# Edge stage of a graph network: row statistics from the head of the batch to its middle, normal rows to its end

### What does this kernel compute?

```python
h = jnp.maximum(_layernorm(x, axis=-1), 0.0)
# first layer: 8 heads of 32, edges sorted by dst
Q, K, V = (h @ W.T + b for each of q, k, v).reshape(-1, 8, 32)
scores = jnp.einsum('ehd,egd->ehg', Q[src], K[tgt]) * scale
attn = jax.nn.softmax(scores, axis=-1)
msg = jnp.einsum('ehg,egd->ehd', attn, V[tgt]).reshape(-1, 256)
out_e = (msg + edge_emb[edge_types]) @ Wo.T + bo
x = x + jax.ops.segment_sum(out_e, src, num_segments=50000)
# second layer: relational, with relu(agg + h2 @ self_loop_weight + bias)
```

### What does the change do?

On VectorE, edge_moments(i+2) (8 bn_stats, 8 bn_aggr) goes from ahead of scores_first(i) to behind turn_values(i), and edge_normal(i+2) (the negative mean times 1/deviation, 4 normalised source tiles) from there to behind turn_attention(i), ahead of queries(i+1). On ACT, edge_scales(i+2) goes from the head of the body to behind turned_sources(i+1), and edge_normal(i+2) (4 normalised target tiles) from ahead of turned_sources(i+1) to behind attention_blocks(i), ahead of values(i+1). TensorE, GpSimd and the transfers keep their order; no instruction is added or taken away.

```diff
@@ VectorE, softmax(b, u) @@
                 turn_values(b)
                 if exists(b + 2):
-                    edge_normal(b + 2, u)
+                    edge_moments(b + 2, u)
                 dve.wait_ge(ex_ready, b + 1)
@@ VectorE, body(i, u) @@
-                if exists(i + 2):
-                    edge_moments(i + 2, u)
                 if exists(i):
                     scores_first(i)
                 if exists(i):
                     softmax(i, u)
                 if exists(i):
                     turn_attention(i)
+                if exists(i + 2):
+                    edge_normal(i + 2, u)
                 if exists(i + 1):
                     queries(i + 1)
@@ ACT, body(i, u) @@
-                if exists(i + 2):
-                    edge_scales(i + 2, u)
                 if exists(i + 1):
                     turned_targets(i + 1)
...
                 if exists(i - 2):
                     edge_out(i - 2)
-                if exists(i + 2):
-                    edge_normal(i + 2, u)
                 if exists(i + 1):
                     turned_sources(i + 1)
+                if exists(i + 2):
+                    edge_scales(i + 2, u)
                 if exists(i - 2):
                     tile_sums(i - 2, u)
                 if exists(i + 1):
                     keys_by_block(i + 1)
                 if exists(i):
                     attention_blocks(i)
+                if exists(i + 2):
+                    edge_normal(i + 2, u)
                 if exists(i + 1):
                     values(i + 1)
```

### What did one profiled run look like?

How to read it: one execution, slowest core, us unless ns; L and a number is a source line. 1 busy time by engine, 2 the same in 40 slices (tenths; PEclk the granted TensorE clock), 3 DMA queues, 4 the chain that set the end, 5 groups by cost and what they waited for, 6 DMA issues and landing times. The chain is left out here.

```text
span 3611.3 us, 114421 instructions
## 1 busy us (share of the span) xinstructions
PE 2825.8 (78%) x41360; PEld 2037.8 (56%) x41360; DVE 2939.8 (81%) x8021; ACT 2685.4 (74%) x6427; POOL 2567.6 (71%) x2030
## 2 busy tenths in 40 slices
PE   0788888888888888888888477778777788875766
PEld 0577777777777777777776234444443444433665
DVE  3688888888888888887887388888888888886998
ACT  0788888888788888787887277777777777775776
POOL 3477777777777777777775478888888887886332
PEclk9899999999999999999999699999999999998788
DMA  8344444444444444444443233333333333332787
GB/s 270 109 82 81 84 82 82 81 85 81 78 85 81 82 83 85 78 81 80 79 84 70 71 41 41 41 41 41 41 41 41 41 40 40 41 41 32 258 289 264
DMA packets 356425, 311.15 MB, mean 86 GB/s; under 512 B 61724, under 2 KB 315441, under 8 KB 355736
## 3 DMA queue, kind: packets, MB, share of 16 engines
q0 software_dynamic: 150528, 128.58, 25.4%
q1 hardware_dynamic: 201774, 154.36, 14.0%
q10 hardware_dynamic: 4074, 27.62, 2.3%
HBM read 156.06 MB, written 128.47 MB: 79 GB/s over the span
## 5 line engine op out<-in xcount | busy, mean ns | idle before, releaser
L462 POOL DMA_INDIRECT hg<-in_x,g_idx x784 | 807.5, 1030 | 319.6 <-issue 232.4
L1515 PE MATMUL psum<-w_rel,hTs 128*128 128x512 f32 x784 | 412.2, 652 | 147.8 <-DVE own_sc L967 106.9
L528 POOL DMA_INDIRECT hg<-x,g_idx x392 | 391.7, 999 | 129.5 <-issue 129.5
L1515 PE MATMUL psum<-w_rel,hTd 128*128 128x512 f32 x784 | 393.9, 626 | 103.8 <-DVE own_sc L967 74.8
L1156 ACT COPY k_blk<-psum 32x1024 f32<-32x1024 f32 x392 | 393.6, 1004 | 37.2 <-PE psum L1349 23.1
L1143 ACT COPY a_blk<-a_turned 32x1024 f32<-32x1024 f32 x392 | 409.0, 1043 | 9.5
L485 POOL DMA_INDIRECT x<-summed_b,s_idx_b x196 | 322.2, 1644 | 130.0 <-DVE s_idx_b L839 56.6
L485 POOL DMA_INDIRECT x<-summed,s_idx x196 | 320.1, 1633 | 121.9 <-issue 79.2
L545 POOL DMA_INDIRECT agg<-summed_b,s_idx_b x196 | 318.3, 1624 | 73.1 <-issue 58.4
L545 POOL DMA_INDIRECT agg<-summed,s_idx x196 | 315.2, 1608 | 77.2 <-issue 57.9
L722 DVE BATCH_NORM_STATS2 row_stats_of<-hg 128x6 f32<-128x128 f32 x784 | 161.2, 279 | 212.5 <-DMA hg<-in_x,g_idx 183.3
(11 more groups left out here) (206 smaller groups left out, 8102.9 us busy)
## 6 DMA issues: line engine op xcount, KB each, us to landing
m_dense<-m_strip SPq DMA_DIRECT2D x1568, 32.0 KB
agg<-b_self SPq DMA_DIRECT2D x98, 256.0 KB
x<-in_x ACTq DMA_DIRECT2D x10, 2500.0 KB, 46.5
hg<-in_x,g_idx POOLq DMA_INDIRECT x784
k_blk<-x SPq DMA_DIRECT2D x28, 448.0 KB, 3.9
a_blk<-x SPq DMA_DIRECT2D x28, 448.0 KB, 3.8
hg<-x,g_idx POOLq DMA_INDIRECT x392, 2.6
own_sc<-agg SPq DMA_DIRECT2D x14, 448.0 KB, 4.7
```

The source lines that it names most:

```text
L462: nc.gpsimd.indirect_dma_start(hg[:, 2 * J * u + s, :], None, x, bass.IndirectOffsetOnAxis(ap=g_idx[:, 2 * J * u + s:2 * J * u + s + 1], a ...
L528: nc.gpsimd.indirect_dma_start(hg[:, J * q + j, :], None, x1, bass.IndirectOffsetOnAxis(ap=g_idx[:, J * q + j:J * q + j + 1], axis=0)).the ...
L1515: last = nc.tensor.matmul(y[:, 512 * a:512 * (a + 1)], r_T[u][:, P * j:P * (j + 1)], w_rel[:, 4 * a:4 * (a + 1), :].rearrange("p r o -> p ...
```

### What were the times without the change?

| | |
|---|---|
| median of 3 runs | 3595.8 us |
| the profiled execution | 3613.1 us, span 3611.3 us |
| TensorE busy | 2825.8 us (78%) |
| VectorE busy | 2939.8 us (81%) |
| ACT busy | 2685.4 us (74%) |
| GpSimd busy | 2567.6 us (71%) |
| busy from 200 to 1800 us: TensorE, VectorE, ACT, GpSimd | 1368.79, 1335.84, 1315.16, 1234.30 us |
| granted TensorE clock from 200 to 1800 us | 0.99 |

### Faster or slower?

Run time went up by 8.0%.

The changed kernel took 3887.1 us (median of 4 runs, 3872.2 to 3894.8) against 3596.8 us before (median of 4); the ratio is 1.080 with a 95% interval of 1.077 to 1.083. That is 290 us more, where 137 us more was forecast. The profiled execution has a span of 3883.3 us.

A forecast was written before the change was run, and what follows sets the result against it. The prediction took a loop over ACT and TensorE (a_blk copies, messages to keys, k_blk copies) to set the batch, no engine being full; +2.5 - 1.13 = about +1.4 us a batch, times 98 = +137 us: 3733 us, range 3675 to 3775.

The forecast's parts named there:

- The main cause: ACT and TensorE, edge stage: a_blk, normal rows, turn and messages run one after the other; net about +1.4 us a batch.
- The step that failed: TensorE's turn of the normal target rows, charged at 0.66 us, as when it ran inside the wait for a_blk.
- The term for the order: ACT and TensorE: normal rows 1.65 us, turn 0.66 us, hand-overs about 0.2 us ahead of the messages; +2.5 us a batch.
- The gain: TensorE's out_e wait ahead of the turned sources goes, as statistics no longer precede scores on VectorE; at most -1.13 us a batch.
- The strongest way to the other side: TensorE's turn stays hidden as ACT and VectorE run ahead; only 1.13 us a batch seen, 111 us less, 3485 us; little weight.

### Why was the prediction right in direction and wrong in size?

**The main cause: half foreseen.** The change made the kernel 290 us slower (3887.1 us against 3596.8) by two effects of one move. On ACT the normal target rows now stand behind a_blk, the four copies of attention weights that TensorE's messages need; and TensorE turns these rows ahead of the messages. So the turn waits for the rows and holds up the messages, which costs about 105 us, and in that wait TensorE's granted clock falls, which costs about 186 us. The first effect is what the prediction said. With the turn placed behind the messages on TensorE, and everything else of the change kept, the kernel took 3595.1 us, as before the change. With the one move of ACT's normal target rows, and nothing else of the change, it took 3889.3 us. So that one move, met by a turn that is queued ahead of the messages, makes the whole loss; moving the statistics, the scales and the source rows adds nothing to it.

**The step that failed: durations taken at the old clock.** The prediction's sum charged the turn at 0.66 us and left the messages at 1.95 us, both read where TensorE ran at 2.4 GHz, and had no term for what a longer standstill does. The new wait, 3.5 us in the mean, comes in every batch. In a batch cut from the trace the granted clock fell in it from 1.00 to 0.50, and the turn then took 1.12 us and the messages 3.64 us, 2.15 us more than at the old clock; in other batches the slow stretch was shorter. Over all 98 batches the messages took 321.9 us instead of 193.0, the turn 103.7 instead of 64.7, and the products of edge_out (those with wo), which follow the messages, 370.4 instead of 346.8: together 191.5 us, or 2.0 us a batch. With three needless wide products in that wait, which kept the clock at 1.00, the kernel took 3701.3 us: the clock is 186 of the 290 us. The remaining 105 us (3701.3 - 3596.8) is what the order costs at full clock.

**The term for the order, a little too high.** Forecast were +2.5 us a batch for normal rows, turn and hand-overs, and -1.13 us for a wait of TensorE further down the loop that would go, so about +1.4 us. In the kernel with the wide products, at full clock, the messages start 2.31 us behind the end of a_blk (1025.03 - 1022.72) instead of 0.09, so +2.2 us. The batch takes 19.93 us against 19.05, +0.88 us, so waits further down the loop took up 2.22 - 0.88 = 1.34 us. Both terms were off in the same direction, and without the clock the forecast of 137 us would have been 32 us too high (137 - 105). Over 98 batches 0.88 us makes 86 us. The batch of 19.05 us is read from a profiled execution of the kernel before that took 3613.1 us, 16 us above the median; between the two profiled executions the difference of the spans is 3700.9 - 3611.3 = 89.6 us, which the 86 us nearly explain. The excess of 32 us brought the forecast nearer to the measured 290 us, which was luck.

**The gain, real as an offset, its cause not settled.** The prediction said that TensorE's wait for out_e (the copy of the edges' outputs on ACT, 1.13 us a batch) would go because the statistics leave the head of VectorE's batch. The wait went. But it went as well when the statistics stayed at the head and only ACT's normal target rows moved, as a longer batch takes it up; and it went with the turn behind the messages, where the batch was 18.8 us and so no longer than before. Either is enough. In the changed kernel the moved statistics were worth nothing: 3887.1 us with them, 3889.3 us without. VectorE's wait for gathered rows, 1.8 us a batch before, nearly vanished in the longer batch too, and fell only to 53.3/85 = 0.6 us with the turn behind the messages.

**The strongest way to the other side** was that the freed VectorE and ACT run ahead, so that the turn stays hidden, 3485 us. In this order the turn could not be hidden: the normal rows begin only when a_blk ends, and the messages had waited for just that before. Even with the turn out of the way the kernel only came back to 3595.1 us. TensorE then waited 1.9 us a batch, before 0.3 us, for q_tok, the queries that VectorE now copies behind the normal source rows, and its clock was 0.96 from 200 to 1800 us. Whether another place for the source rows would bring a gain was not tried.

### What carries over to other kernels?

When work moves to a later place on one engine, look at the queue of the engine that consumes it: what stands behind the consumer waits too, needed or not, and here putting the consumer one place later undid the whole loss. When a change lengthens a wait of TensorE that recurs in each batch, do not price what follows at its old duration; see in the trace what the clock was after waits of that length. A wait further down the same loop takes up part of an added delay whether or not the change removes its cause: here 1.34 of 2.22 us. Book it as an offset to that delay, and not as a gain that would stay without it.

### What did the runs show of the hardware that was not expected?

Needless work can make a kernel faster: three wide products in TensorE's 3.7 us wait took 186 us off 3887.1 us, as the granted clock stayed at 1.00 instead of 0.89. The same filling as 20 narrow transposes, 40 more in a loop of two batches, raised instruction traffic from 0.39 to 7.18 MB, stopped the scores for 4.40 and 2.67 us in one pass, and made the kernel 165 us slower (4052.6 us); that the stops are the loading of instructions is inferred.

Three kernels show what a recurring wait of TensorE went with, from 200 to 1800 us. In the kernel before, the longest wait of a batch was that ahead of the messages, 1.2 us in the mean and 1.6 us at most, and the clock was 0.99. With the turn behind the messages, the wait for q_tok was 1.9 us in the mean and 3.5 us at most, and the clock was 0.96. In the changed kernel, the wait for the normal target rows was 3.5 us in the mean and 3.9 us at most, and the clock was 0.89.
